# Where the second layer norm is applied, where two groups of row maxima stand on TensorE, and the order of two copies behind a gate exponential

**Profile.** How to read it: one execution, slowest core, us unless ns; L and a number is a source line. 1 busy time by engine, 2 the same in 40 slices (tenths; PEclk the granted TensorE clock), 3 DMA queues, 4 the chain that set the end, 5 groups by cost and what they waited for, 6 DMA issues and landing times.

```text
span 1832.1 us, 46825 instructions
## 1 busy us (share of the span) xinstructions
PE 1671.4 (91%) x16884; PEld 1463.8 (80%) x16884; DVE 1213.8 (66%) x3943; ACT 899.1 (49%) x2113; POOL 848.0 (46%) x2318
## 2 busy tenths in 40 slices
PE   6999748999999999999999999999999999999986
PEld 6999646888888888888888888888888888888875
DVE  6411235777777777777777777777777777777743
ACT  0000024555565555555555556566555555556541
POOL 2000024555555555555555555555555555555531
PEclk9999868999999999999999999999999999999986
DMA  7777411222222222222222222222222222222200
GB/s 292 249 249 257 149 51 55 61 62 62 62 62 58 55 58 58 57 57 58 62 62 62 61 61 62 56 58 59 57 57 57 58 61 62 62 62 61 55 8 11
DMA packets 149103, 144.93 MB, mean 79 GB/s; under 512 B 19856, under 2 KB 143760, under 8 KB 144528
## 3 DMA queue, kind: packets, MB, share of 16 engines
q1 hardware_dynamic: 134736, 132.40, 24.5%
q10 hardware_dynamic: 14144, 9.64, 1.6%
HBM read 64.00 MB, written 19.27 MB: 45 GB/s over the span
## 4 chain that ended last, share of the span: by engine, by line
PE 50%; DVE 18%; ACT 8%; issue 5%; POOL 4%; DVEq 0%; POOLq 0%; ACTq 0%
PE Z L775 12%; PE W L775 12%; PE X L775 7%; PE W L848 6%; PE W L771 4%; PE Y L775 4%; DVE fq L1331 4%; ACT xn L1107 3%; PE W L924 3%; DVE conv_t L1324 2%; POOL rstd L647 2%; ACT yT L1104 2%; DVE stat L1265 2%; DVE h L1451 2%; ACT fq L1107 2%
## 5 line engine op out<-in xcount | busy, mean ns | idle before, releaser
L1290 DVE TENSOR_REDUCE mxb<-X 98x5 f32<-98x490 f32 (+1 forms) x512 | 291.5, 611 | 154.9 <-PE X L775 154.9
L1121 ACT ACTIVATE probs<-Y 98x490 f32<-98x490 f32 (+1 forms) x512 | 244.2, 529 | 187.2 <-PE Y L775 186.9
L647 POOL TENSOR_TENSOR rstd<-vare,mhalf 98x2 f32<-98x2 f32 x128 | 89.6, 700 | 338.7 <-DVE vare L1273 337.4
L666 POOL TENSOR_SCALAR_AFFINE_SELECT probs<-probs 98x294 f32<-98x294 f32 x512 | 217.7, 449 | 0.0
L663 POOL TENSOR_TENSOR hold<-mhalf 98x1 f32<-98x1 f32 x320 | 61.8, 193 | 287.0 <-ACT probs L1121 282.6
L775 PE MATMUL Z<-xnT,tables 128*96 128x196 f32 (+1 forms) x1024 | 164.1, 346 | 0.7 <-ACT xnT L1104 0.7
L1324 DVE TENSOR_SCALAR conv_t<-fq,convs 64x196 f32<-64x196 f32 x64 | 44.7, 698 | 172.8 <-ACT fq L1107 172.8
L775 PE MATMUL Y<-qstack,kstack 99*98 99x196 bf16 (+1 forms) x1536 | 146.3, 231 | 8.4 <-DMA qstack<-mT 4.8
L775 PE MATMUL X<-maskn,ident 98*98 98x294 bf16 (+2 forms) x704 | 139.5, 287 | 8.9 <-DMA qstack<-parts 6.0
L322 PE MATMUL Y<-weff,xts 128*128 128x192 f32 x768 | 132.8, 330 | 15.2 <-DVE weff L397 15.2
L775 PE MATMUL X<-kstack,qstack 96*98 96x196 bf16 (+1 forms) x1536 | 143.4, 229 | 0.0
(11 more groups left out here) (157 smaller groups left out, 3959.4 us busy)
## 6 DMA issues: line engine op xcount, KB each, us to landing
qstack<-parts SPq DMA_DIRECT2D x384, 73.5 KB, 2.7
kstack<-parts SPq DMA_DIRECT2D x384, 73.5 KB, 2.7
xts<-xt SPq DMA_DIRECT2D x24, 1152.0 KB, 5.4
ha<-h_tokens SPq DMA_DIRECT2D x64, 147.0 KB
hr<-h_tokens SPq DMA_DIRECT2D x64, 147.0 KB
out<-res SPq DMA_DIRECT2D x64, 147.0 KB
h_tokens<-hos ACTq DMA_DIRECT2D x96, 96.0 KB, 3.7
xts<-xe SPq DMA_DIRECT2D x8, 1152.0 KB, 5.4
```

Of the source, the lines that this page charges most:

```text
L647: o.mark(nc.gpsimd.tensor_tensor(r[:, :], var[:, :], mhalf[:, :], ALU.pow))
L666: nc.gpsimd.affine_select(out=own_blocks, in_=own_blocks, compare_op=ALU.is_ge, fill=0.0, base=0, pattern=[[0, E], [1, TB]], channel_multi ...
L1121: nc.scalar.activation(probs[:, g, bank, 0:USED[bank]], Y[0:TB, bank, 0:USED[bank]], ACT.Exp).then_inc(sem["cexp"], 1)
L1290: nc.vector.tensor_reduce(mxb[:, g, 5 * bank:5 * bank + blocks], X[0:TB, bank, 0:blocks * TB].rearrange("p (n j) -> p n j", n=blocks), AX_ ...
```

**Starting point.**

| what | number |
|---|---|
| time, median of 3 runs (lowest to highest) | 1834.91 us (1834.35 to 1838.65) |
| the profiled execution's own time, and its span | 1834.38 us, 1832.1 us |
| TensorE matmul busy, whole span | 1671.4 us (91%) |
| VectorE, ScalarE, GpSimd busy, whole span | 66%, 49%, 46% |
| from 600 to 1600 us of the span: TensorE, VectorE, ScalarE, GpSimd busy | 943.88, 745.80, 587.68, 548.97 us |
| image steps in that stretch | 42 |
| granted TensorE clock in that stretch, share of full speed | 1.00 |

**Reference program.**

```python
h = tok(x)
h = h + attn(layernorm(h))     # 12 heads of 16, causal softmax, relative positions, projection
h = h + ffn(layernorm(h))      # 3 attention experts of 64, top-2 gate of 3, projection
```

**Change tried.** Five things change in the order of a step. TensorE runs the third group of scores (`b_group(st, 2)`) straight behind `cp_whole` and the fourth ahead of `c_group(st, 2)` and `d1`. VectorE takes the third maxima ahead of `residual_first`, and the fourth, with `max_pairs`, ahead of `gate_last` and `qk_rests`. The second normalisation is applied on VectorE, by one subtract-and-multiply per block, between the statistics and `qk_sums`. GpSimd makes only the power for it, no shift. ScalarE runs `sums_out` ahead of the gate's exponential.

```diff
@@ -112,7 +112,7 @@
 
 
 
-OWN = dict(norm=4, norm2=4, dev=2, dev2=2, max=6, fmax=4, comb=2, conv=2, gate=3, gate2=9, yn=1, top=2)
+OWN = dict(norm=4, norm2=4, dev=2, max=6, fmax=4, comb=2, conv=2, gate=3, gate2=9, yn=1, top=2)
 
 
 class Step:
@@ -523,7 +523,6 @@
         stat2 = sb("stat2", [TB, 2, 6])
         mv2 = sb("mv2", [TB, 2, 2])
         rstd2 = sb("rstd2", [TB, 2])
-        shift2 = sb("shift2", [TB, 2])
         vare2 = sb("vare2", [TB, 2])
         xnT = sb("xnT", [128, 2, T])
         xn2T = sb("xn2T", [128, 2, T])
@@ -637,7 +636,7 @@
 
             @block.gpsimd
             def _(pool):
-                own = {name: Order(pool, own_sem[name], OWN[name]) for name in ("dev", "dev2", "max", "fmax")}
+                own = {name: Order(pool, own_sem[name], OWN[name]) for name in ("dev", "max", "fmax")}
 
                 def deviation(st, stage, var, m, r, to, ready, done, apply, o):
 
@@ -652,8 +651,12 @@
                 def deviation_first(st):
                     deviation(st, NEXT, vare, mv, rstd, shift, "var_ready", "rstd_ready", "xn_ready", own["dev"])
 
-                def deviation_second(st):
-                    deviation(st, DE, vare2, mv2, rstd2, shift2, "var2_ready", "rstd2_ready", "xn2_ready", own["dev2"])
+                def power_second(st):
+
+                    wait_ready(pool, st, "var2_ready", DE)
+                    wait_ready(pool, st, "xn2_ready", DE, back=1)
+                    nc.gpsimd.tensor_tensor(rstd2[:, :], vare2[:, :], mhalf[:, :], ALU.pow
+                                            ).then_inc(sem["rstd2_ready"], 1)
 
                 def causal(st, stage, p, ready, done, first=0):
 
@@ -747,7 +750,7 @@
                     if full[C]:
                         causal_c(st, 1)
                     if full[DE]:
-                        deviation_second(st)
+                        power_second(st)
                     if full[F]:
                         causal(st, F, fprobs, "fexp", "fmasked")
                     if full[C]:
@@ -1054,6 +1057,8 @@
                         c_group(st, 1)
                     if full[DE]:
                         cp_whole(st)
+                    if full[B]:
+                        b_group(st, 2)
                     for b in range(2):
                         if full[DE]:
                             cp_side(b)
@@ -1064,13 +1069,11 @@
                     if full[A]:
                         qk_sides()
                     if full[B]:
-                        b_group(st, 2)
+                        b_group(st, 3)
                     if full[C]:
                         c_group(st, 2)
                     if full[DE]:
                         d1(st)
-                    if full[B]:
-                        b_group(st, 3)
                     if full[F]:
                         f2(st)
                     if full[C]:
@@ -1136,9 +1139,6 @@
                 def apply_first(st):
                     apply(st, NEXT, ha[:, st.slot(NEXT, 2)], rstd, shift, xn, "rstd_ready", "xnT_ps", "xn_ready")
 
-                def apply_second(st):
-                    apply(st, DE, h2[:, st.slot(DE, QUAD)], rstd2, shift2, xn2, "rstd2_ready", "xn2T_ps", "xn2_ready")
-
                 def project_f(st):
                     wait_ready(act, st, "fqk_ps", DE)
                     k = st.slot(DE, 2)
@@ -1226,8 +1226,6 @@
                         values_a(st)
                     if full[F]:
                         exp_f(st)
-                    if full[DE]:
-                        apply_second(st)
                     if full[A]:
                         highs(st)
                     if full[C]:
@@ -1249,9 +1247,10 @@
                     if full[DE]:
                         values_f(st)
                         cross(st)
-                        gate_exp(st, DE, 2, 1, "gmax_in", "gexp")
                     if full[C]:
                         sums_out(st)
+                    if full[DE]:
+                        gate_exp(st, DE, 2, 1, "gmax_in", "gexp")
 
             @block.vector
             def _(dve):
@@ -1451,6 +1450,15 @@
                     nc.vector.tensor_tensor(flat(h2[:, st.slot(DE, QUAD)]), W[0:TB, 1, 0:2 * D], flat(hr[:, st.slot(DE, 2)]), ALU.add
                                             ).then_inc(sem["h2_ready"], 1)
 
+                def apply_second(st):
+                    wait_ready(dve, st, "rstd2_ready", DE)
+                    wait_ready(dve, st, "xn2T_ps", DE, back=1)
+                    k = st.slot(DE, QUAD)
+                    for b in range(2):
+                        ins = nc.vector.tensor_scalar(xn2[:, b, :], h2[:, k, b, :], mv2[:, b, 0:1], rstd2[:, b:b + 1],
+                                                      ALU.subtract, ALU.mult)
+                    ins.then_inc(sem["xn2_ready"], 1)
+
                 def residual_last(st):
                     k = st.slot(F, 2)
                     n = st.image(F + 2)
@@ -1477,20 +1485,22 @@
                         max_b(st, 1)
                     if full[F]:
                         gate_top(st)
+                    if full[B]:
+                        max_b(st, 2)
                     if full[DE]:
                         residual_first(st)
                         norm_second_stats(st)
-                    if full[B]:
-                        max_b(st, 2)
+                    if full[DE]:
+                        apply_second(st)
                     if full[A]:
                         qk_sums(st)
+                    if full[B]:
+                        max_b(st, 3)
+                        max_pairs(st)
                     if full[F]:
                         gate_last(st)
                     if full[A]:
                         qk_rests(st)
-                    if full[B]:
-                        max_b(st, 3)
-                        max_pairs(st)
                     if full[F]:
                         combine(st)
                     if full[DE]:
```

**Forecast.** TensorE was taken to bound the pipeline, though not alone, with waits of 0.91 and 0.43 us a step. A loop lengthened by 0.4 to 0.5 us a step, 25 to 35 us in all, gave 1858 us, range 1815 to 1890.

**Outcome.** New time over old: 1.0384, so slower.

The changed kernel takes 1905.75 us (median of four runs, 1905.04 to 1908.38) against 1835.03 us: a ratio of 1.0384, 95% interval 1.0366 to 1.0402. It is 71 us slower, and above the predicted range of 1815 to 1890 us.

What follows compares the result with a forecast made beforehand.

Steps and rivals of the forecast that it cites:

- the loop of 24.2 to 24.4 us: Predicted length of a step, against about 23.8 us before: 0.4 to 0.5 us more a step, 25 to 35 us in all.
- The wait for the copied sums goes: TensorE's wait of 0.43 us a step should go, since the copies no longer stand behind a gate exponential.
- The wait for the normalised rows shrinks little: TensorE's wait of 0.91 us a step should shrink little: third maxima (1.13 us) precede the residual, third scores delay the projection.
- ScalarE's copy waits for the rest, and the combination, the query projections and the convolution come late behind it: Fourth maxima (1.13 us) ahead of qkrest delay ScalarE's next copy and what follows; convolution estimated 0.7 us later in its step.
- the sums that follow on VectorE then start 0.2 us later or more: On VectorE, behind the two normalising operations, the sums were to start at least 0.2 us later.
- the two operations: VectorE's two normalising operations, replacing ScalarE's 0.98 us of normalising, reckoned at 0.4 to 1.4 us for both.
- the reciprocal and the second turn on TensorE: They follow the last maxima at once, with only about 0.2 us of slack, so a late convolution lengthens the loop.

**Why the prediction was right in direction and far too small.**

The prediction was 1858 us, from 1815 to 1890; the changed kernel took 1905.75 us. The sum behind it, 25 to 35 us on 1835, gives 1860 to 1870 us; the loop of 24.2 to 24.4 us in it, against 23.83, would be 0.37 to 0.57 us a step and not 0.4 to 0.5.

Main cause: VectorE's second normalisation stood ahead of its addition of the sums (qksum), where VectorE had to stand 0.81 us for GpSimd's power and then work 1.04 us. With this move alone, put into the kernel before, the time rose by 3.5% (1897.99 against 1834.35 us). With the normalisation back on ScalarE and all else as changed, the time was that of before (1838.26 against 1835.94 us). With all of the change, but VectorE normalising behind the addition, so that the power is made meanwhile, the kernel took 1824.66 us against 1834.35 us. So neither the amount of VectorE's work nor the new orders by themselves cost the 71 us, but the place ahead of the addition. That run took both the stand and the work away from there; what each of them cost alone no run shows.

- "The wait for the copied sums goes" was right: 0.43 us a step before, none after. Alone it is worth little: with the copies moved alone the time was 1832.15 against 1835.94 us.
- "The wait for the normalised rows shrinks little" was right, 0.91 to 0.82 us a step, and it does not explain the loss: with the normalisation on ScalarE under the new orders that wait was longer, 1.14 us, and the kernel 68 us faster than as changed.
- "ScalarE's copy waits for the rest, and the combination, the query projections and the convolution come late behind it" was the right mechanism for a part of the loss. The rest (qkrest, what the sums keep when ScalarE's rounded copy is taken off) started 15.17 us behind the head of a step (TensorE's turn of the copied sums) instead of 13.54. I put this down first to the fourth maxima ahead of it. With these alone put behind it again, the kernel still took 1883.36 us, so their place is 22 us of the 71, and that only together with the normalisation ahead of the sums. With the normalisation behind the sums the rest still started 1.25 us and the convolution 0.42 us later than before, and the kernel was faster than before, so a rest that is late by this much does not cost time by itself.
- The first step that failed: "the sums that follow on VectorE then start 0.2 us later or more", and the loop of 24.2 to 24.4 us built on it. I priced the two operations at 0.4 to 1.4 us, and they took 1.04 us. But I put VectorE's stand for the power at nothing, without a reason, and it is 0.81 us in which VectorE has the sums to add and does not. The sums started 0.61 us later than before (12.15 against 11.54 us behind the head), ScalarE's third exponentials with them, and TensorE's fourth scores 0.60 us later. The convolution came 1.03 us late instead of 0.7. The undisturbed step was 24.59 us, 0.76 us more than before, where I had 0.4 to 0.5 us.
- The loop also closed at another place than I said. I looked for it at the reciprocal and the second turn on TensorE. In the undisturbed step that turn comes 2.04 us behind the head, as before. What seems to hold the head of the next step is the last residual, which ends 0.10 us ahead of it and reads the bank that the head writes; no run shows this by itself.
- The second step that failed: the sum took TensorE's clock as unchanged. The granted clock dropped in 13 of 39 steps, which is 0.5 us of the 1.28 us that the mean step grew, or about 29 us of the 71 by that share. With only ScalarE's third exponentials moved ahead of its copy of the sums, TensorE's wait of 0.52 us for them went, the clock stayed at full speed, and the time was 1862.67 us.

**What to carry to other kernels.**

When an operation moves to another engine, price three things on the new one: its work, the stand for its input at the place where it is put, and what comes later for both. As the stand here shows, an engine that runs in order turns another engine's latency into its own; look first for an independent operation to put into that stand, as the addition of the sums was here. The wait that TensorE shows for a result can be the wrong one to go after: a kernel with a longer wait there ran in the time of before, while operations put ahead of a result that another engine's queue waits for cost 3.5%.

**What the runs showed of the hardware that I had not expected.**

The granted clock of TensorE can drop in a kernel whose TensorE is over 90% busy. The stretches of the changed kernel around one drop:

```profile
997.50:1000.80 3.30, 2.62 (x28) 2.51 (x29) 3.13 (x11) 2.09 (x4) 0.53 (x2) 0.95 0.03 8
1000.80:1004.00 3.20, 3.20 (x12) 2.97 (x11) 1.72 (x4) 2.29 (x5) 2.89 (x10) 0.52 0.44 120
1004.00:1006.00 2.00, 2.00 (x18) 1.55 (x16) 0.00 (x0) 1.03 (x3) 2.00 (x4) 1.00 0.38 103
```

For 3.2 us the clock was at 0.52, so nearly all of it at the lower of its two levels, 1.2 of 2.4 GHz. Just ahead TensorE had waited for the normalised rows and, about two microseconds later, 0.52 us for the exponentials. Of the eight kernels three have further waits close to the one for the normalised rows, and in them the clock dropped often: in 13 of 39 steps as changed, in 9 of 40 with the fourth maxima put back, in 9 of 39 with the normalisation on VectorE as the only change. Those with that wait alone there, up to 1.14 us long, dropped in 0 or 1 of 41 steps. With the third exponentials taken ahead of ScalarE's copy of the sums, a second wait of 0.41 us was left too, but some 4.5 us behind the first, and the clock did not drop. That it is the second wait close behind that brings the clock down is argued from this and not shown by itself: the changed kernel's undisturbed steps have the same two waits, and the run that took the second one away moved other work as well. The Trainium skill, "TensorE: Matmul & The Clock Gate", section "A second HAM failure mode: psum-queue depth-cycling", tells of a clock that swings because TensorE is briefly idle between groups of matmuls; the drops here agree with it in kind, and that the short waits are their cause no run shows.

VectorE's operations with the same shape took very different times. One normalising operation of 98 by 192 took 372 to 634 ns (median 494 ns) in the changed kernel, and the pair took 1.04 us there and 0.82 us in the kernel that normalises behind the sums, though GpSimd's mask ran beside most of the pair in both; the convolution's second pass took 0.41 or 1.06 us. In the changed kernel the late rest met a mask of GpSimd: 1.22 us instead of 0.97 us before, and the mask's pair 1.57 us instead of 0.84 us, both of them running at once:

```profile
1050.84 1.57 POOL L669 TENSOR_SCALAR_AFFINE_SELECT probs<-probs 98x294 f32<-98x294 f32 x2
1050.89 1.22 DVE L1313 TENSOR_TENSOR qkrest<-qksum,parts 96x784 f32<-96x784 f32 x1
```

The Trainium skill, "SBUF — State Buffer", section "Who interferes with whom", says that VectorE and GpSimd share a pair of ports to SBUF and that one can block the other there, also where a VectorE operation has two inputs in SBUF and GpSimd's reads SBUF; the rest has two, the mask reads its probabilities there, and the trace agrees, with both longer. No run here took GpSimd's work away to show it alone.
